# Cross attention 1 with its score groups set apart, one mask on ScalarE, value projection in column halves, bf16 idle turns and later expert loads

**Trace summary.** How to read it: one execution, slowest core, us unless ns; L and a number is a source line. 1 busy time by engine, 2 the same in 40 slices (tenths; PEclk the granted TensorE clock), 3 DMA queues, 4 the chain that set the end, 5 groups by cost and what they waited for, 6 DMA issues and landing times.

```text
span 275.8 us, 6263 instructions; the slowest of 8 cores (270.5 to 275.8 us)
## 1 busy us (share of the span) xinstructions
PE 244.7 (89%) x2633; PEld 191.2 (69%) x2633; DVE 165.1 (60%) x330; ACT 120.7 (44%) x206; POOL 66.1 (24%) x56
## 2 busy tenths in 40 slices
PE   0899899999989998979999877959999999989994
PEld 0876687889978545756555757849989888755551
DVE  4888999977830468651126379684984055464332
ACT  1384434545985676360414236143647332261110
POOL 1015738547152100000850004333270000000000
PEclk9999999999999999999999998889999999999999
DMA  6996689996262995038059700299960199100000
GB/s 149 230 346 198 162 245 254 264 265 195 83 210 93 292 314 217 8 147 302 5 170 279 267 2 2 82 321 317 318 267 0 51 308 387 59 0 2 0 2 10
DMA packets 9772, 47.05 MB, mean 171 GB/s; under 512 B 1552, under 2 KB 1936, under 8 KB 6800
## 3 DMA queue, kind: packets, MB, share of 16 engines
q1 hardware_dynamic: 9744, 46.65, 54.3%
HBM read 42.39 MB, written 0.07 MB: 154 GB/s over the span
## 4 chain that ended last, share of the span: by engine, by line
PE 70%; DVE 15%; issue 5%; DMA 4%; ACT 3%; SPq 1%; DVEq 0%; ACTq 0%
PE psA L1081 5%; PE psA L114 4%; DMA rows<-in_rows 4%; PE psB L107 3%; PE psF L74 3%; PE psE L1596 3%; PE psE L92 3%; PE psF L75 3%; PE psF L76 3%; PE psA L74 3%; DVE workspace L1160 2%; PE psA L76 2%; PE psA L75 2%; PE psE L83 2%; PE psA L1582 2%
## 5 line engine op out<-in xcount | busy, mean ns | idle before, releaser
L260 POOL TENSOR_TENSOR pl<-workspace,ph 128x1152 fp32r<-128x1152 f32 x6 | 15.9, 2661 | 46.2 <-ACT ph L254 46.2
L74 PE MATMUL psF<-ctx_hi,ph 128*128 128x258 f32 x68 | 21.1, 311 | 3.2 <-issue 1.9
L76 PE MATMUL psF<-ctx_hi,pl 128*128 128x258 f32 x68 | 19.8, 291 | 0.0
L75 PE MATMUL psF<-ctx_lo,ph 128*128 128x258 f32 x68 | 19.8, 291 | 0.0
L74 PEld LDWEIGHTS psF<-ctx_hi,ph 128*128 128x128 f32 x68 | 13.4, 197 | 3.8 <-issue 2.1
L247 ACT ACTIVATE turned<-turned 128x1024 f32<-128x1024 f32 x8 | 8.5, 1059 | 13.1 <-DVE turned L501 13.1
L75 PEld LDWEIGHTS psF<-ctx_lo,ph 128*128 128x128 f32 x68 | 13.5, 198 | 0.0
L490 DVE TENSOR_TENSOR workspace<-psA,workspace 128x1024 f32<-128x1024 f32 x10 | 11.9, 1218 | 2.7 <-PE psA L76 2.6
L1185 DVE TENSOR_REDUCE workspace<-workspace 128x128 f32<-128x1152 f32 x6 | 13.4, 2246 | 0.1
L76 PEld LDWEIGHTS psF<-ctx_hi,pl 128*128 128x128 f32 x68 | 13.4, 197 | 0.0
L1017 POOL TENSOR_TENSOR slot_b<-slot_b,workspace 128x2048 f32<-128x2048 f32 x1 | 4.6, 4599 | 36.7 <-DMA slot_b<-in_f_w 36.7
(11 more groups left out here) (447 smaller groups left out, 675.2 us busy)
## 6 DMA issues: line engine op xcount, KB each, us to landing
workspace<-workspace SPq DMA_DIRECT2D x32, 128.0 KB, 4.2
turned_e<-in_e SPq DMA_DIRECT2D x3, 768.0 KB, 9.3
probs_e<-in_e SPq DMA_DIRECT2D x3, 768.0 KB, 10.0
rows_e<-in_e SPq DMA_DIRECT2D x3, 768.0 KB, 13.0
slot_b<-in_f_w SPq DMA_DIRECT2D x2, 1024.0 KB, 7.2
probs_h<-in_f_h SPq DMA_DIRECT2D x2, 1024.0 KB, 8.0
rows_h<-in_f_h SPq DMA_DIRECT2D x2, 1024.0 KB, 14.9
weights_e<-in_e SPq DMA_DIRECT2D x2, 768.0 KB, 13.2
```

The source lines that it names most:

```text
L74: pe.matmul(out, lh, rh, start=start, stop=False)
L75: pe.matmul(out, lh, rl, start=False, stop=False)
L76: return pe.matmul(out, ll, rh, start=False, stop=stop)
L260: engine.tensor_tensor(w.pl[e % 2][:, 0:w.tiles, :], pr, w.ph[e % 2][:, 0:w.tiles, :].bitcast(F32), ALU.subtract).then_inc(w.rested, 1)
```

**Starting point.**

- median of 3 runs: 279.37 us
- the profiled execution: 277.59 us
- its span, slowest core (core 0): 275.8 us, cores 270.5 to 275.8
- mean granted TensorE clock, core 0: 0.988 of full
- TensorE matmul busy: 244.7 us (89%), 2633 records, and 2633 weight loads
- VectorE, ScalarE, GpSimd busy: 165.1, 120.7, 66.1 us
- one pair's largest scores (line 1185): 2.25 us each, 6 of them
- chain that ended last: TensorE 70%, VectorE 15%, issue 5%, DMA 4%, ScalarE 3%

**Computes.**

```python
xn, ln = layer_norm(ctx, g_x, b_x), layer_norm(latents, g_l, b_l)      # (1024, 256), (64, 256)
q = ln @ Wq * 64 ** -0.5                                               # (64, 1024)
k, v = split(concatenate([xn, ln]) @ Wkv)                              # (1088, 1024) each
sim = where(mask, q k^T, -max)                                         # per head (64, 1088)
out = softmax(sim) @ v                                                 # per head (64, 64)
x = x + layer_norm(out @ Wout, g_o, b_o)
```

**Modification.**

1. `keep_clock` reads the identity tile as bf16 and multiplies 512 columns instead of 128 in fp32.
2. `weigh_values` computes only the two quarters that are used, with 64-column weights, 64 columns, and the two halves of the array's columns in turn: 8 records a pair instead of 4. `weigh_copy_values` copies them in one instruction instead of two.
3. In cross attention 1, the mask of the latents' group (which is the same for all columns of a row) is added by ScalarE (`first_masked`), with a semaphore of its own.
4. TensorE's order in the chunk loop changes: the first score group of the next chunk stands between the lead's and the rest's sums of this one, the other two together after four tiles of sums. For chunk 1, VectorE masks its first group between the two shifts of chunk 0. The last key unit moves ahead, and `keep_clock` is called for three more matmuls.
5. The load of expert couple 0 waits for the last score group of cross attention 1 instead of the last key unit; the entries behind it keep their own conditions.
6. Two semaphores (`latents_hi`, `latents_lo`) become one.

```diff
 def keep_clock(pe, k, bank, count):
+    ident = k.ident[:, :].bitcast(BF16)
     for _ in range(count):
-        pe.matmul(bank[:, 0:P], k.ident[:, :], k.ident[:, :], start=True, stop=True)
+        pe.matmul(bank[:, 0:HALF], ident[:, 0:P], ident[:, None, :].to_broadcast([P, 2, 2 * P]), start=True, stop=True)
...
         for d in range(KD):
-            last = pe.matmul(to[:, c * P:(c + 1) * P], wv[:, d, p * P:(p + 1) * P], k.uT[p % 2][:, d, :],
-                             start=(d == 0), stop=(d == KD - 1))
+            for h in range(2):
+                rows, at = slice(N * h, N * h + N), p * P + N * h
+                last = pe.matmul(to[rows, c * N:(c + 1) * N], wv[:, d, at:at + N], k.uT[p % 2][:, d, rows],
+                                 start=(d == 0), stop=(d == KD - 1))
...
-    for part in range(2):
-        rows = slice(DH * part, DH * part + DH)
-        last = a.activation(k.headT[rows, first:first + count, :],
-                            of[rows, 0:count * P].rearrange("p (c q) -> p c q", c=count)[:, :, part * N:part * N + N], ACT.Copy)
-    last.then_inc(w.valued_copied, count)
+    a.activation(k.headT[:, first:first + count, :], of[:, 0:count * N].rearrange("p (c n) -> p c n", c=count),
+                 ACT.Copy).then_inc(w.valued_copied, count)
...
 # cross1_vector
-    masked(0, range(1))
+    masked_group(0, 0)
     tops_of_first()
     peak_of(0)
-    shift(0)
+    shift(0, 0)
+    masked_group(1, 0)
+    shift(0, 1)
+    masked_group(1, 1)
     for j in range(1, CHUNKS):
-        need(v, w.rested, 0 if j == 1 else w.before + 2 * j - 2)
-        masked(j, range(GROUPS9))
+        if j >= 2:
+            v.wait_ge(w.rested, w.before + 2 * j - 2)
+            masked_group(j, 0)
+            masked_group(j, 1)
         top_of(j, 0)
...
 # cross1_scalar
+    def first_masked(j):
+        n = j * GROUPS9 + MASKED_GROUPS
+        a.wait_ge(c.scored, n + 1)
+        need(a, w.rested, 0 if j <= 1 else w.before + 2 * j - 2)
+        of = cross1_score(k, n).rearrange("p (h u n) -> p h u n", h=2, n=N)[:, :, 0:2, :]
+        a.activation(c.pr[j % 2][:, 0, :].rearrange("p (e h n) -> p h e n", e=2, h=2), of, ACT.Identity,
+                     bias=c.maskb[:, 0:1]).then_inc(c.first_masked, 1)
...
         weigh_exp(a, w, cross1_pair(c, second), c.shifted, second)
+        if j < CHUNKS:
+            first_masked(j)
         weigh_lead(a, w, cross1_pair(c, second), second)
...
 # cross1_tensor, scores(j, groups)
-            need(pe, c.masked, n - SCORE_BANKS + 1)
+            if g == 1:
+                need(pe, c.first_masked, j)
+            else:
+                need(pe, c.masked, MASKED_GROUPS * j + g // 2)
...
     for j in range(1, CHUNKS + 1):
         first, ended = 2 * j - 2, 2 * j - 4
-        if j < CHUNKS:
-            scores(j, range(min(j - 1, 1), SCORE_BANKS))
+        if j == 1:
+            scores(1, range(0, 1))
+            keys1_make(pe, k, 1)
         if j >= 3:
             weigh_values(pe, k, w, wv, ended - 2, 2, k.psC)
         if j >= 2:
             weigh_sums(pe, k, w, ended + 1, range(0, LAST_SCORES_AFTER))
         if j < CHUNKS:
-            scores(j, range(SCORE_BANKS, GROUPS9))
+            scores(j, range(1, GROUPS9))
         if j >= 2:
             weigh_sums(pe, k, w, ended + 1, range(LAST_SCORES_AFTER, K9))
         weigh_sums_of_lead(pe, k, w, first)
+        if j < CHUNKS - 1:
+            scores(j + 1, range(1))
+        weigh_sums_of_rest(pe, k, w, first)
         if j == 1:
-            keys1_make(pe, k, 1)
-        weigh_sums_of_rest(pe, k, w, first)
+            pe.wait_ge(k.p1.taken, KEY_UNITS - 1)
+            keep_clock(pe, k, k.psC, 3)
         if j < CHUNKS:
             turn_top(j)
         if j >= 2:
             pe.wait_ge(w.valued_copied, w.before + ended)
             weigh_turn(pe, k, w, ended, 2)
-        if j < CHUNKS - 1:
-            scores(j + 1, range(1))
         if j < CHUNKS:
             spread(j)
...
-        (*e1(0), "turned_e0", made), (*e1(1), "turned_e1", made), (*e1(2), "turned_e2", made), (*e1(3), "weights_e0", made),
+        (*e1(0), "turned_e0", scored(3)), (*e1(1), "turned_e1", made), (*e1(2), "turned_e2", made), (*e1(3), "weights_e0", made),
```

More of the change, by code:

```diff
@@ L1100 @@
 GROUPS9 = len(TILE_GROUPS)
+MASKED_GROUPS = 2
 SCORE_BANKS = 2
@@ L1137, in cross1_vector @@
     v.wait_ge(q.n.copied, q.n.nth_turned)
-    v.tensor_copy(k.hiT[:, :, 0:N], k.yT[:, :, :]).then_inc(c.latents_hi, 1)
+    v.tensor_copy(k.hiT[:, :, 0:N], k.yT[:, :, :]).then_inc(c.latents_split, 1)
     v.wait_ge(q.n.normed, q.n.nth)
[L1140 to L1143, removed]
+    v.tensor_copy(k.hi[0:N, 0, 0:D], k.y[:, :]).then_inc(c.latents_split, 1)
+    v.wait_ge(c.latents_split, 2)
+    v.tensor_tensor(k.loT[:, :, 0:N], k.yT[:, :, :], k.hiT[:, :, 0:N].bitcast(F32), ALU.subtract).then_inc(c.latents_split, 1)
+    v.tensor_tensor(k.lo[0:N, 0, 0:D], k.y[:, :], k.hi[0:N, 0, 0:D].bitcast(F32), ALU.subtract).then_inc(c.latents_split, 1)
     v.memset(c.latent_keys[:, :, N:P], 0.0)
@@ L1160, in masked_group @@
         v.tensor_tensor(to, of, bias, ALU.add).then_inc(c.masked, 1)
-    def masked(j, groups):
-        for g in groups:
-            masked_group(j, g)
     def tops_of_first():
@@ L1174, in tops_of_first @@
             chain(v.tensor_tensor(tops, tops, pr[:, t:t + 2, :], ALU.max))
-        masked_group(0, 2)
         chain(v.tensor_tensor(tops[:, 0, :], tops[:, 0, :], tops[:, 1, :], ALU.max))
-        v.wait_ge(c.masked, GROUPS9)
+        v.wait_ge(c.first_masked, 1)
         v.tensor_tensor(c.top, tops[:, 0, :], pr[:, 0, :], ALU.max).then_inc(c.topped, 2)
     def top_of(j, e):
-        v.wait_ge(c.masked, (j + 1) * GROUPS9)
+        v.wait_ge(c.masked, (j + 1) * MASKED_GROUPS)
+        v.wait_ge(c.first_masked, j + 1)
         need(v, c.topT, j)
@@ L1190, in peak_of, with shift @@
         v.tensor_reduce(c.peak[:, :], topT, AX.X, ALU.max).then_inc(c.peaked, 1)
-    def shift(j):
+    def shift(j, e):
         v.wait_ge(c.spread, j + 1)
-        for e in range(2):
-            part = c.pr[j % 2][:, :, e * P:(e + 1) * P]
-            v.tensor_tensor(part, part, peakb[:, None, e, :].to_broadcast([P, K9, P]), ALU.subtract).then_inc(c.shifted, 1)
-    masked(0, range(1))
+        part = c.pr[j % 2][:, :, e * P:(e + 1) * P]
+        v.tensor_tensor(part, part, peakb[:, None, e, :].to_broadcast([P, K9, P]), ALU.subtract).then_inc(c.shifted, 1)
+    masked_group(0, 0)
     tops_of_first()
     peak_of(0)
-    shift(0)
+    shift(0, 0)
+    masked_group(1, 0)
+    shift(0, 1)
+    masked_group(1, 1)
     for j in range(1, CHUNKS):
-        need(v, w.rested, 0 if j == 1 else w.before + 2 * j - 2)
-        masked(j, range(GROUPS9))
+        if j >= 2:
+            v.wait_ge(w.rested, w.before + 2 * j - 2)
+            masked_group(j, 0)
+            masked_group(j, 1)
         top_of(j, 0)
@@ L1210, in cross1_vector @@
         weigh_invert(v, k, w, 2 * j - 2)
-        shift(j)
+        shift(j, 0)
+        shift(j, 1)
     weigh_invert(v, k, w, PAIRS - 3)
@@ L1233, in cross1_scalar @@
     a.activation(c.latent_rows, k.psA[0:N, :], ACT.Copy).then_inc(c.latents_copied, 1)
+    def first_masked(j):
[5 more added lines that the diff above has]
+                     bias=c.maskb[:, 0:1]).then_inc(c.first_masked, 1)
+    first_masked(0)
     keys1_take(a, k, 2)
@@ L1273, in cross1_tensor @@
     query_project_tensor(pe, k, q, "wq1")
-    pe.wait_ge(c.latents_lo, 2)
+    pe.wait_ge(c.latents_split, 4)
     for half in range(2):
@@ L1737, in allocate @@
     c = k.c1 = Names(w=weighing(K9, PAIRS), n=norm_tensors(sc, "o1_norm", norms, 5, 0), **sems(
-        "c1", "latents_hi latents_lo latents_made latents_copied latents_turned latents_keyed scored masked topped topT peaked spread shifted done "
+        "c1", "latents_split latents_made latents_copied latents_turned latents_keyed scored masked first_masked topped topT peaked spread shifted done "
         "lifted"))
```

**Effect.** Run time went down by 2.5%.

The changed kernel takes 272.61 us (median of 5 runs) beside 279.40 for the kernel before, measured together with it: ratio 0.9753, 95% interval 0.9707 to 0.9798, 2.5% faster. The profiled executions are 277.59 and 272.61 us, 4.98 apart, where the sum had 4.1. In some executions the cores of one die or both show a lower granted clock (0.90 in the one among these five) and the time is some per cent longer: the medians in this document count them, the ratios and the readings of cores leave them out (without the one among the five, the changed kernel's median is 272.1 us).

A forecast was written before the change was run, and what follows sets the result against it. It took the slowest core to bound the time, losing 3.9 us in cross attention 1, with stalls read as instruction fetch. Terms -2.8, -0.4, -0.4, -0.5 sum to -4.1: 277.59 to 273.5, plus 1.8 gives 275.3 us; range 271.5 to 281.

The forecast's parts named there:

- Late loads, -2.8: Cross attention 1: later expert loads let instruction fetches meet an empty queue, ending the stall; -2.8 us, bounds 0 and -5.2.
- Another core takes its place: Core 0 gains 3.9 us in cross attention 1, but core 3, latest to start it, becomes slowest, ending at 273.0.
- stays where it is, at all cores: Chunk 0's score groups: record counts ahead change by -33 and +32, so the issue stall at 159.70 does not move.
- Chunk 0's mask, -0.4: Chunk 0 of cross attention 1: idle ScalarE takes VectorE's mask of the latents' tile out of the chain; -0.4 us.
- The loop, -0.4: Chunk loop of cross attention 1: turn to spread saves 1.4 us, the way back costs 1.0; bounds -1.4 and +1.0.
- Column halves, -0.5: Value projection: lone pairs even, doubles and stage ends gain from half-column records; -0.5 us, bounds -3 and +7.
- The rival that the halves run one after the other: Value projection: the halves do not overlap in accumulation; +7.2 us instead of -0.5, time 283.0; chance 0.12.
- keep_clock, 0: Clock-keeping calls: a 512-column bf16 record costs the same 0.22 us a call; 0, bounds +-0.5 us.
- The offset of +1.8: Median shown lies 1.8 us above the profiled execution; added to 273.5 to give 275.3 us.
- No fetch gain: Rival: slow cores lose their time anyway, by a stall in another block or another late core; 278.1 us, chance 0.27.
- Loads reach the experts: Rival: the late expert loads arrive after they are needed, some 9 us late at 180 GB/s; 284 us, chance 0.04.
- All cores like core 1: Rival: every core matches core 1, -5.2 us from the loads and -1.3 from the rest; 272.9 us, chance 0.05.

The follow-up runs named there:

- e1: Kernel before with only the late expert loads (first couple waits for the last score group): 275.21 us, ratio 0.9898.
- e2: Changed kernel with the expert loads put back on their old, early condition: 280.88 us, ratio 1.0078 against the kernel before.
- e3: Kernel before with only the value projection in column halves and its single copy: 281.48 us, ratio 1.0124.
- e6: Changed kernel with each bf16 identity turn cut into two records of 256 columns: 272.18 us, ratio 0.9751 against the kernel before.
- e11: Changed kernel with the latents' tile masked by VectorE again instead of ScalarE: 273.14 us, ratio 0.9824 against the kernel before.
- e8: Kernel before with the new order, ScalarE's mask and merged semaphore; early loads, full-width values, fp32 identity turns: 275.15 us, ratio 0.9868.
- e4: Changed kernel with the value projection back at full width and two copies: 273.96 us, ratio 0.987 against the kernel before.
- e7: Kernel before with both the late expert loads and the value projection in column halves: 273.54 us, ratio 0.9805.
- e5: Kernel before with only the bf16 keep_clock, one record a call instead of two: 280.07 us, ratio 1.002.
- e10: e2 with the 16 identity turns ahead of cross 0 as 104 bf16 records instead of 16: 274.04 us, ratio 0.9839 against the kernel before.
- e12: e8 with the 16 identity turns ahead of cross 0 as 64 bf16 records, 32 records more: 277.43 and 278.93 us, no ratio.
- e9: e8 with the 16 fp32 identity turns ahead of cross 0 each cut into two narrower ones, 32 records more: 286.82 us, ratio 1.0305.

**Why the prediction came out as it did.**

The time lies inside the stated range, and the sign and the main mechanism held. But the forecast time was 2.7 us too high, one term had the wrong size, one the wrong reason, the offset did not survive, and part of what was put down to a stall was the clock.

**Late loads, -2.8: held.** The stall went on every core, by e1 alone too (2.8 us, 0.0102 of 278.5; by its interval 1.5 to 4.2). The gain of 3.9 us that the prediction gave core 0 was too much for a stall of 1.93: 1.0 is the half clock behind it, and 1.0 was lost before the loads began. It did not enter the sum, which went by the core that comes latest. "Another core takes its place" came true: core 6 is slowest, it starts the stage at 156.13, near the 156.69 that was assumed. The prediction treated the term as independent of the others, and that was wrong. The halves and the bf16 turns change record counts, and with early loads they bring stalls of 3.4 to 4.9 us (e2, e3): in the finished kernel the loads' place is worth 0.0325 (e2 less after), 9 us, against the 2.8 of e1; a part of that is that `made` comes earlier there. Had only this one condition been left out, the change would have been slower. The Trainium skill ("Runtime: NRT & Kernel Launch", Instruction fetch mechanics) calls the cost of crossing a block boundary "mostly hidden". Here that holds for the edges behind chunk 0 in after, where next to nothing is loaded and no wait of 0.3 us stands; it does not hold in chunk 0 (0.70 to 1.52 us on six cores), and least of all in score groups under loads (up to 4.94 in e3). Among sums under loads it can hold: on core 6 after, a packet moves at 199.5, with the couples loading, and no wait follows, as the prediction had it.

**The edge of chunk 0 "stays where it is, at all cores": missed on two.** -33 and +32 records kept the edge, one record further on, and cores 1, 2, 3, 5, 6, 7 still wait 0.70 to 1.52 us. Cores 0 and 4 have no such row: they start the stage at 153.56 and 153.92, and their packets move at 153.0 and 153.5, while that of core 6 moves 1.4 us after its start. On core 6 the wait costs 0.7 us (e6).

**Chunk 0's mask, -0.4: held** (0.33 by e11).

**The loop, -0.4: right as a number, wrong in its reason.** Core 1 went from 35.12 to 34.70. The three segments from turn to spread came out as forecast, and so did the chunk-2 wait. Between the two marks the cores need 43.7 to 44.5 us, where 44 to 45.5 was given. But the order alone (e8) leaves the loop at 35.3, the order without half columns (e4) at 35.27, half columns in the old order (e7) at 35.06 to 35.11 on seven cores; only both together give 34.6 to 34.7. The step that failed is "ScalarE's copy becomes one instruction instead of two; hidden nearly everywhere, not counted". In chunk 3 the copy of the values stands at the head of the chain copy, exp, exp, mask, tops, and the start of the tops moves by 0.71 us (e4). So with full-width values the way back costs 1.7 more than before instead of the +1.0 allowed for (e4, core 0, against core 1 before), and with the halves 1.1.

**Column halves, -0.5: the term that was mis-sized.** The start of the records 0.03 us apart held: 16 of them are busy for 0.69 us where 8 took 1.16; so did a single visit, which is about even: in cross 0 on core 1, two rounds take 7.71 and 7.70 us instead of 7.58 and 7.59, the next two 5.16 and 5.15 instead of 5.22 and 5.25. What was missed is the serial ends, where TensorE, ScalarE's copy and line 92 follow each other. The end of cross 0, from the last scores to the last line 92, takes 15.44 us on core 1 before and 14.98 in e3, 15.30 in e4 and 14.77 in after (-0.5 either way; the remaining 0.1 to 0.2 is not the halves'). The stretch from the last spread to the end is 71.6 us in e4 and 70.8 in after (core 4, -0.8), and the loop has -0.6 (35.27 against 34.56 to 34.70). That is about -1.9, inside the bounds of -3 and +7. The rival that the halves run one after the other is out: in after 16 weight loads of 138 ns each are done in 0.55 us, beside running records of 222 ns, against the rule of the Trainium skill quoted for it ("TensorE: Matmul & The Clock Gate", The mechanism).

**keep_clock, 0: held in cost.** Twenty calls take 4.49 us instead of 4.73, and e5 is at 1.002. It acts through the edges, as above.

**The offset of +1.8: missed.** I added to the sum what the median had over the profiled execution. After, both are 272.61. Of the 2.7 us between 275.3 and 272.6, 1.8 is this and 0.9 the sum, for which the halves more than account. The record suggests where the offset came from. Over the 43 executions of before that count, the slowest core's mean granted clock is 0.984 (0.988 in the profiled one) and the cores of one execution end 6.1 us apart on average; over the four of after it is 0.998, and they end 3.1 us apart. In 26 of the 43 the slowest core of before had a lower clock than the profiled one's, and in after there is next to nothing of this to add. As an estimate from these clocks, 0.014 of 275 us is 3.9 us, if all of it was lost at the half clock; that falls on terms already counted, and on no term of the prediction by name.

**The clock, in no term.** The prediction saw that the first matmul behind the stall was slow, and priced nothing by it. With late loads, cores with a mean granted clock below 0.996 are 18 of 48 in e1 and 17 of 40 in e7, which have the old order, and 6 of 48 in e4, none of 40 in e6 and none of 32 in after, which have the new one. So the new order seems to spare TensorE half-clock stretches as well; its waits of 1.82 us for VectorE in chunk 1 are gone. No run was made for this, and why a given wait is or is not followed by such a stretch stays open.

**The rivals.** "No fetch gain" fell with e1. "Loads reach the experts" did not occur: the page's DMA line shows them done at 243, ahead of their use. "All cores like core 1" (272.9) came within 0.3 us of the measured time, by luck: the cores do not all start the stage like core 1, and the missing part came from the halves.

What stays open is why cores with one program and the same edge differ (e10, cores 1 and 3: packet at 170.5 or 176.0), and with it the size of a stall on a given core.

**What to carry to other kernels.**

When a trace shows waits that nothing in the program explains, compare the position of the stall with the count of records since the last one, and look at what the DMA engines are doing: bulk loads that nobody needs soon should be issued behind stretches of many short matmuls. A load that waits for a semaphore moves when the order of work moves, though its condition stays the same (e2). Before judging a small edit of TensorE's program by its time, move the edges by some dozens of records that cost nothing and time it again: 88 of them moved this kernel by 2.4% (e10), 32 by about 1% (e12, two executions only), more than most edits. And a wait of TensorE can cost more than its length; read the granted clock behind it. And a copy that is "hidden" has to be followed through its engine's queue, to the instruction that another engine waits for.

**What the runs showed of the hardware.**

- An instruction packet that moves amid the expert loads left TensorE dry for 3.41 us (e2) and 4.13 us (e3), against 0.65 to 1.68 us for the one in chunk 0, where less is loading (q1 at 23% of the engines beside the packet of the earlier trace rows, 121% in e2).
- From the half microsecond in which the packet moves to TensorE's next matmul 1.8 to 3.2 us pass in each stall looked at: from 156.5-157.0 to 159.70 before, from 172.0-172.5 to 174.76 in e2, from 177.0-177.5 to 180.07 in e3, from 176.0-176.5 to 178.39 in e10, from 177.0-177.5 to 179.33 in e12.
- Column halves of the array overlap even with the same rows: 128x64 records 0.03 us apart in accumulation (after). For a lone pair, entering this mode and leaving it again costs about what the pair gains: 0.12 us more in two rounds of cross 0, 0.06 and 0.10 less in two others.
- A 64-column fp32 record of the identity took 0.22 us (40 in 8.63, e9) near the start of the kernel, a 128-column one 0.16 (20 in 3.21, e8). After the narrow ones the 512-column records stood 0.43 us apart until 28.6 us and 0.23 from then on, as in e8 from the first on. Records of this shape stand 0.43 us apart in before where the granted clock is 0.50 (core 0, from 173.20); in e9 the profile shows a granted clock of 1.00 throughout. What slowed them is open.
- On core 0 before, TensorE idled 1.82 and 1.93 us and then ran at a granted clock of 0.50, until 173.8 and 187.4 us; core 7 idled 1.28 us and kept 1.00.
